# Expanded q through a zeroed DRAM array, sums of exponentials four steps at once, division behind the squares

## The edit

The block diagonal of q is no longer computed on VectorE. Two arrays in DRAM, one for each half of a tile, are zeroed once; a first transfer writes the merged q (128 x 128) on the diagonal blocks of one, and a second one reads the whole array (128 x 2,048) to SBUF. SyncE issues both between the stores of the linear layer. `reduce_p` runs for four steps in one batch, every fourth step, with a fourth buffer of exponentials, and `STEP_MMS` is shared out anew with the same sum of 148. On VectorE the copy of the variance goes to the front of a tile, and the even half's division follows the squares; TensorE's variance matmul moves from step 0 to step 7 of the tile. Weights of column group 14 are loaded in quarters at three points, the fourth quarter first, and the first of the last matmul groups takes its 32 parts in that order; VectorE adds group 14's identity (`eye(14)`) in tile 12 of group 12 instead of behind it.

```diff
-STEP_MMS = (15, 20, 13, 22, 17, 20, 18, 23)
+STEP_MMS = (11, 20, 20, 21, 13, 21, 21, 21)
...
+LAST_AR = max(BY_AR)
+FIRST_U = tuple(range(24, 32)) + tuple(range(24))
...
+    qd_d = dram("qd", [2, 128 * 2048], BF16, "Internal")
...
-                    if h >= 2 and h != 14:
+                    if h >= 2:
...
+                g.wait_ge(s_wqr.h, NQP)
+                for hf in range(2):
+                    s_qz.inc(g.memset(QE[hf], 0.0))
...
-                    g.wait_ge(s_qx.h, 2 * a)
+                    g.wait_ge(s_qd[0].h, 16 * a)
+                    g.wait_ge(s_qd[1].h, 16 * a)
...
                 load_w(13)
+                g.wait_ge(s_vs.h, T)
+                load_quarter(14, 3)
+                g.wait_ge(s_g.h, LAST_AR + 1)
+                load_quarter(14, 0)
+                load_quarter(14, 1)
                 g.wait_ge(s_ga.h, T)
                 g.wait_ge(s_hw.h, T)
-                load_w(14)
+                load_quarter(14, 2)
                 load_w(15)
...
-                    if k == NA - 20:
-                        sy.wait_ge(s_ve.h, 4)
-                        s_c2.inc(sy.dma_start(m["dmask0"], dmask_h.ap()), 16)
-                sy.wait_ge(s_qe.h, T)
-                s_c2.inc(sy.dma_start(m["dmask"], dmask_h.ap()), 16)
-                for k in range(NA, NB - 6):
+
+                def q_out(a, hf):
+                    sy.wait_ge(s_qm.h, 2 * a + hf + 1)
+                    if a >= 1:
+                        sy.wait_ge(s_qx[hf].h, 16 * a)
+                    dst = bass.AP(qd_d.tensor, hf * 128 * 2048,
+                                  [[16 * 2048, 8], [2048 + 128, 16], [1, 128]])
+                    s_qd[hf].inc(sy.dma_start(dst, QM[hf]), 16)
+
+                def q_in(a, hf):
+                    sy.wait_ge(s_qd[hf].h, 16 * (a + 1))
+                    if a >= 1:
+                        sy.wait_ge(s_s.h, 8 * (a - 1) + 4 * hf + 4)
+                    src = qd_d[hf, :].rearrange("(p n) -> p n", p=128)
+                    s_qx[hf].inc(sy.dma_start(QE[hf], src), 16)
+
+                sy.wait_ge(s_qz.h, 2)
+                for hf in range(2):
+                    dst = qd_d[hf, :].rearrange("(p n) -> p n", p=128)
+                    s_zd.inc(sy.dma_start(dst, QE[hf]), 16)
+                sy.wait_ge(s_zd.h, 32)
+                for hf in range(2):
+                    q_out(0, hf)
+                for hf in range(2):
+                    q_in(0, hf)
+                q_moves = []
+                for a in range(T - 1):
+                    q_moves += [(8 * a + 4, q_out, a + 1, 0), (8 * a + 4, q_out, a + 1, 1),
+                                (8 * a + 5, q_in, a + 1, 0), (8 * a + 8, q_in, a + 1, 1)]
+                for k in range(NA, NB):
+                    while q_moves and done_step(k) > q_moves[0][0]:
+                        _, move, a, hf = q_moves.pop(0)
+                        move(a, hf)
+                    if k == NB - 3:
+                        assert not q_moves
+                        sy.wait_ge(s_vm.h, 2 * T)
+                        s_c3.inc(sy.dma_start(m["iota"], iota_h.ap()), 16)
+                        s_c3.inc(sy.dma_start(m["rbb"], rb_d.unsqueeze(0).to_broadcast([128, 15])), 16)
+                        s_c3.inc(sy.dma_start(m["emi"], em_d.unsqueeze(0).to_broadcast([128, 15])), 16)
                     store_z(k)
...
-                        te.wait_ge(s_qx.h, 2 * a + hf + 1)
+                        te.wait_ge(s_qx[hf].h, 16 * (a + 1))
...
-                    if n >= 2 and n % 2 == 0:
-                        reduce_p(n - 2)
-                        reduce_p(n - 1)
+                    if n >= 4 and n % 4 == 0:
+                        for x in range(4):
+                            reduce_p(n - 4 + x)
...
-                            if i == 0 and a >= 2:
-                                var_x(a - 2, 2 * a - 1)
+                            if i == 7 and a >= 1:
+                                var_x(a - 1, 2 * a + 1)
...
-                        if k == FIRST[12] - 1 and c == 16:
+                        if k == FIRST[12] - 1 and c == 28:
...
-                    for c in range(NCH):
+                    for x in range(NCH):
+                        c = x if t else FIRST_U[x]
...
-                    if n >= 3:
-                        sc.wait_ge(s_nd.h, n - 2)
+                    if n >= 4:
+                        sc.wait_ge(s_nd.h, n - 3)
                     for x in range(2):
-                        s_ex.inc(sc.activation(PB[n % 3][:, x * 1024:x * 1024 + 1024], pS[x],
+                        s_ex.inc(sc.activation(PB[n % 4][:, x * 1024:x * 1024 + 1024], pS[x],
                                                AF.Exp, scale=SCALE_Q))
...
-                def expand(a, hf):
-                    if a == 0:
-                        own()
-                    else:
-                        v.wait_ge(s_qm.h, 2 * (a - 1) + 1 + hf)
-                    if a == 1 and hf == 0:
-                        v.wait_ge(s_c2.h, 32)
-                    if a >= 1:
-                        v.wait_ge(s_s.h, 8 * (a - 1) + 4 * hf + 4)
-                    s_qx.inc(v.tensor_tensor(
-                        QE[hf].rearrange("p (j d) -> p j d", j=16),
-                        QM[hf].unsqueeze(1).to_broadcast([128, 16, 128]),
-                        m["dmask" if a else "dmask0"].rearrange("p (j d) -> p j d", j=16),
-                        ALU.mult))
...
                 def squares(a):
                     v.wait_ge(s_fold.h, a + 1)
+                    v.wait_ge(s_xt.h, min(2 * a + 3, 2 * T))
...
                 for a in range(T):
+                    if a >= 2:
+                        variance(a - 2)
                     if a >= 1:
                         extract(2 * a - 1)
                     if a + 1 < T:
                         bounds(a + 1)
-                    if a >= 1:
-                        expand(a, 1)
-                    if a >= 2:
-                        variance(a - 2)
                     if a >= 1:
                         div(2 * a - 1)
                     if a + 1 < T:
...
                                 eye(h)
                             sum_eighth(h, 2 * (a - SUM_AT[h]))
                     extract(2 * a)
-                    if a + 1 < T:
-                        expand(a + 1, 0)
-                    div(2 * a)
                     if a >= 1:
                         squares(a - 1)
+                    div(2 * a)
```

More of the change, by code:

```diff
@@ L212, in build_program @@
     idf_h = nc.inline_tensor(eye, "c_idf")
-    dm = (p[:, None] % 16 == np.arange(16)[None, :]).astype(np.float32)
-    dmask_h = nc.inline_tensor(bf(np.repeat(dm, 128, axis=1)), "c_dmask")
     low = (p % 32 < 16).astype(np.float32)
@@ L258, in build_program @@
         b1 = place(regT, ("qe0", 2048, BF16), ("qe1", 2048, BF16), ("p0", 2048, BF16),
-                   ("p1", 2048, BF16), ("dmask", 2048, BF16), ("vm0", 512, BF16),
+                   ("p1", 2048, BF16), ("p3", 2048, BF16), ("vm0", 512, BF16),
                    ("vm1", 512, BF16), ("e0", 128, F32), ("ou0", 128, F32),
@@ L269, in build_program @@
         b1 = place(b1, ("e1", 128, F32), ("ou1", 128, F32), ("rc", 64, F32))
-        place(b1, ("dmask0", 2048, BF16))
         place(b1, ("x4", 512, F32))
@@ L326, in build_program @@
         QE = [m["qe0"], m["qe1"]]
-        PB = [m["p0"], m["p1"], m["p2"]]
+        PB = [m["p0"], m["p1"], m["p2"], m["p3"]]
         KM = [[m["km00"], m["km01"]], [m["km10"], m["km11"]]]
@@ L362, in build_program @@
         s_q = mk("s_q"); s_qe = mk("s_qe"); s_vq = mk("s_vq"); s_ve = mk("s_ve")
-        s_c2 = mk("s_c2"); s_pz = mk("s_pz")
-        s_km = mk("s_km"); s_vm = mk("s_vm"); s_qx = mk("s_qx"); s_s = mk("s_s")
+        s_qz = mk("s_qz"); s_pz = mk("s_pz"); s_zd = mk("s_zd")
+        s_km = mk("s_km"); s_vm = mk("s_vm"); s_qx = [mk(f"s_qx{i}") for i in range(2)]; s_s = mk("s_s")
         s_ex = mk("s_ex"); s_nd = mk("s_nd"); s_xt = mk("s_xt"); s_tr = mk("s_tr")
         s_xp = mk("s_xp"); s_sh = mk("s_sh"); s_qm = mk("s_qm")
-        s_pp = mk("s_pp")
+        s_pp = mk("s_pp"); s_qd = [mk(f"s_qd{i}") for i in range(2)]
         s_dv = mk("s_dv"); s_mn = mk("s_mn"); s_sx = mk("s_sx"); s_ot = mk("s_ot"); s_fold = mk("s_fold")
@@ L406, in load_w, with load_quarter @@
                     for j in range(4):
-                        s_w[s][j].inc(g.dma_start(slab(h, 8 * j, 8 * j + 8),
-                                                  wt_d[h, :, 8 * j:8 * j + 8, :]), 16)
+                        load_quarter(h, j)
+                def load_quarter(h, j):
+                    s_w[SLOT[h]][j].inc(g.dma_start(slab(h, 8 * j, 8 * j + 8),
+                                                    wt_d[h, :, 8 * j:8 * j + 8, :]), 16)
                 for j in range(4):
@@ L483, in merge @@
                     if a >= 2:
-                        g.wait_ge(s_qm.h, 2 * (a - 1))
+                        g.wait_ge(s_qm.h, 2 * a)
                     s_pp.inc(g.tensor_scalar(out=m["ql"], in0=q_, scalar1=low_, scalar2=None,
```

(57 more changed lines are left out.)

## What the kernel has to compute

```python
# x: 16,384 rows of 4,096
q = einsum('bsD,Ddh->bsdh', x, Wq) + bq          # 128 elements x 32 heads
k, v = x @ Wk + bk, x @ Wv + bv                  # 128 elements each
scores = einsum('bsdh,bse->bsde', q, k) / sqrt(128)
...
x = layernorm(x + attention)
probs = softmax(x @ router_W.T + router_b)       # 15 wide, top 8 kept
h = einsum('btd,erd->bter', x, A)                # 8 experts, rank 16
x = layernorm(x + x @ base_W.T + base_b + 2 * (h * w) @ B)
```

## Baseline

| What | Value |
|---|---|
| time, median of 3 | 1247.51 us |
| profiled execution, its time | 1250.25 us |
| profiled execution, span of the slowest core | 1248.7 us |
| TensorE busy | 1178.3 us (94%) |
| VectorE busy | 803.2 us (64%) |
| ScalarE busy | 443.8 us (36%) |
| GpSimd busy | 302.1 us (24%) |
| matmuls of `scores`, from and to | 518.3 to 899.3 us |

### Profiler output for the unedited kernel

One profiled execution on the slowest core, in us unless ns is written; L12 is line 12 of the kernel. 1 busy time (PEld: TensorE's weight loads), 2 busy tenths in 40 slices (PEclk: granted clock), 3 DMA queues, 4 the chain that ended last, 5 costly groups with the idle time before them and its releaser, 6 DMA issues.

```text
span 1248.7 us, 27268 instructions; the slowest of 8 cores (1239.5 to 1248.7 us)
## 1 busy us (share of the span) xinstructions
PE 1178.3 (94%) x10215; PEld 898.4 (72%) x10236; DVE 803.2 (64%) x1108; ACT 443.8 (36%) x721; POOL 302.1 (24%) x446
## 2 busy tenths in 40 slices
PE   2899999999999999999998999989999989999996
PEld 1677878888888888776666666667789966555553
DVE  0800036959595955587788778877655535889994
ACT  0011111111111100377776767667611100446655
POOL 5100001112020120222422422323100012656661
PEclk9999999999999999999999999999999999999998
DMA  9999999999999994000400310400593065777985
GB/s 141 167 170 167 171 163 173 158 157 167 172 162 175 175 167 76 23 14 15 83 15 14 67 26 15 79 14 14 87 139 57 14 98 124 221 205 219 297 298 203
DMA packets 78897, 153.13 MB, mean 123 GB/s; under 512 B 9648, under 2 KB 36528, under 8 KB 78512
## 3 DMA queue, kind: packets, MB, share of 16 engines
q0 software_dynamic: 24192, 89.26, 45.9%
q1 hardware_dynamic: 54576, 62.12, 17.4%
HBM read 193.41 MB, written 47.19 MB: 193 GB/s over the span
## 4 chain that ended last, share of the span: by engine, by line
PE 46%; DMA 25%; DVE 15%; issue 9%; ACT 2%; POOL 2%; DVEq 0%; SPq 0%; ACTq 0%; another core or an unknown queue 0%; POOLq 0%
PE pF L645 27%; DMA wqs<-wq 14%; DVE wqk L1044 5%; PE pS L688 5%; DMA y<-yo 4%; DMA xT<-xt 3%; PE pF L820 3%; PE pF L640 2%; PE pS L704 2%; PE pN L720 2%; DVE wr L1018 2%; DVE sq L1182 2%; DMA w<-wt 1%; PE pM L841 1%; POOL row L538 1%
## 5 line engine op out<-in xcount | busy, mean ns | idle before, releaser
L645 PE MATMUL pF<-w,xT 128*128 128x256 bf16 x6656 | 774.6, 275 | 31.5 <-DVE w L1009 12.4
L645 PEld LDWEIGHTS pF<-w,xT 128*128 128x128 bf16 x6656 | 643.0, 99 | 152.5 <-issue 75.8
L915 ACT ACTIVATE p<-pS 128x1024 bf16<-128x1024 f32 x256 | 248.0, 1020 | 157.3 <-PE pS L704 156.9
L1044 DVE TENSOR_REDUCE wqk<-wqs 128x64 bf16<-128x2048 bf16 x64 | 144.0, 2281 | 168.3 <-DMA wqs<-wq 168.2
L895 ACT ACTIVATE za<-pF 128x256 bf16<-128x256 f32 x112 | 42.9, 383 | 359.7 <-PE pF L645 359.7
L538 POOL TENSOR_TENSOR row<-tm,row 128x512 bf16<-128x512 f32 x96 | 110.8, 1156 | 95.1 <-DVE tm L1347 86.0
L820 PE MATMUL pF<-w,xT 128*128 128x512 bf16 x512 | 126.3, 380 | 5.2 <-DMA w<-wt 5.0
L1018 DVE TENSOR_REDUCE wr<-w 128x64 bf16<-128x2048 bf16 x36 | 130.7, 3655 | 0.1
L57 POOL DMA_DIRECT2D wqs<-wq x64 | 33.9, 531 | 254.8 <-DVE wqk L1044 246.2
L820 PEld LDWEIGHTS pF<-w,xT 128*128 128x128 bf16 x512 | 49.9, 98 | 60.9 <-issue 6.7
L407 POOL DMA_DIRECT2D w<-wt x60 | 32.3, 557 | 207.8 <-PE pF L645 97.6
(11 more groups left out here) (139 smaller groups left out, 971.9 us busy)
## 6 DMA issues: line engine op xcount, KB each, us to landing
w<-wt POOLq DMA_DIRECT2D x64, 512.0 KB, 15.0
wqs<-wq POOLq DMA_DIRECT2D x64, 512.0 KB, 11.2
y<-y SPq DMA_DIRECT2D x80, 256.0 KB, 7.2
xT<-xt POOLq DMA_DIRECT2D x32, 512.0 KB, 79.6
y<-yo SPq DMA_DIRECT2D x48, 256.0 KB, 3.5
z<-za SPq DMA_DIRECT2D x112, 64.0 KB, 9.3
row<-z SPq DMA_DIRECT2D x16, 448.0 KB, 7.0
z<-zo SPq DMA_DIRECT2D x96, 64.0 KB, 1.5
```

Of the source, the lines that this page charges most:

```text
L645: ins = te.matmul(out[:, 0:HW], xT[:, t, c, :], W[SLOT[h]][:, c, :], start=(c == 0), stop=(kind == "z" and c == NCH - 1))
L915: s_ex.inc(sc.activation(PB[n % 3][:, x * 1024:x * 1024 + 1024], pS[x], AF.Exp, scale=SCALE_Q))
L1044: s_wqr.inc(v.reduce_sum(m["wqk"][:, at_q:at_q + 64], src, axis=AX.X))
```

## A guess before measuring

The prediction took TensorE to bound the attention stage and summed 1247.5 - 14.2 - 3 - 5 + 6 + 2 + 2 = 1235 us, between 1223 and 1247 us, with a chance of 0.87 of within 2%.

## Timing with the edit

The kernel now needs 0.67% more time.

| What | Before | Changed |
|---|---|---|
| time, median of 4 | 1247.44 us | 1255.54 us |
| profiled execution, its time | 1250.25 us | 1254.66 us |
| profiled execution, span of the slowest core | 1248.7 us | 1253.1 us |
| TensorE busy | 1178.3 us | 1173.9 us |
| VectorE busy | 803.2 us | 767.6 us |

The changed kernel is slower: the ratio of its time to that of the kernel before is 1.0067, 95% interval 1.0054 to 1.008, some 8 us. A second comparison gave 1.0054 (1.0037 to 1.0072). Some executions of a program take far longer than the rest, whatever the kernel (1358.36 us once for the kernel before); the ratios leave them out. VectorE has 36 us less to do, but TensorE, which sets the time, waits longer than before: on core 1 the rows of its waits over the whole span add up to 67 us, before to 57 us.

A forecast was written before the change was run, and what follows sets the result against it.

The forecast's parts named there:

- The 14.2 us in which the transpose waits for VectorE's variance copy go: Attention stage, TensorE: with the copy moved to the front and the expansion gone, 8 waits at the transpose vanish, -14.2 us.
- A batch of sums of exponentials for four steps instead of two batches for two gives -3 us: Attention stage, TensorE: 32 batches fewer, at an estimated 0.1 us of switching in each, save 3 us.
- Weights loaded earlier give -5.0 us: Last columns, L820: weights loaded by quarters and earlier remove 5.0 us of waits.
- The stall behind the squares: Step 7, TensorE: variance matmul waits for the even half's division, 0 to 0.9 us in 15 tiles, +6 us.
- The round trip of the expanded q through DRAM: Between tiles: out and back takes some 6 us, about 8 us are available; +2 us for sharing DMA engines with weights.
- Nothing for the stage ahead of attention: Stage computing q and k: the prediction's sum has no term for it.
- 2 us for less clock in a denser TensorE: TensorE: a denser engine may be granted less clock, +2 us.
- 1262 us at the slow end: Slower case: round trip misses step 0 in all 15 tiles by 2 us, plus the full squares stall, about 1262 us.

## Review

### Why the prediction was wrong

The forecast was 1235 us, 12 us faster; the kernel became 8 us slower. The main cause: **the small matmul for the variance was moved into step 7 of the tile, where VectorE has not yet finished the extraction of the sums, the squares and the division, and its waits, 15.2 us on the slowest core where 6 us were forecast, cancel the 14.2 us of waits at the transpose that the change removes.** With that matmul put back in step 0, and VectorE's copy of its result with it, the ratio to the kernel before went from 1.0054 to 1.0067 down to 0.9883, some 21 to 23 us, and the waits vanished. With the gain cancelled, a late load of weights, which the forecast had at nothing, and one late read make the sum positive. The stall alone would not have turned the sign: 15.2 us in place of 6 make the forecast 1244 us.

Point by point:

- *The 14.2 us in which the transpose waits for VectorE's variance copy go.* Right: no such wait is left on any core.
- *A batch of sums of exponentials for four steps instead of two batches for two gives -3 us.* Right in size. Before, a batch of two stretched the way from the scores to the next column matmul from 0.33 us (701.64 to 701.97) to 0.87 us (704.59 to 705.46); after, a batch of four stretches it to 1.32 us (831.03 to 832.35). So 0.99 us stands for 2 x 0.54 us, and over 32 pairs 2.9 us are saved (each length read in one tile).
- *Weights loaded earlier give -5.0 us.* Right: no wait for weights is left behind the attention stage on core 1, where 5.1 us stood before, and from the last scores to the end the kernel takes 341.6 us for 345.8 us.
- *The stall behind the squares costs 0 to 0.9 us in each of 15 tiles, taken as +6 us.* This is the step that failed: the mechanism was right, the term was sized too small. Even the two lengths were near: TensorE got to step 7 8.7 us after the batch of sums (8.5 forecast), VectorE's chain ended 9.6 us after it (9.3 forecast). The forecast's own lengths give 0.8 us in each of 15 tiles, 12 us, but half of that was taken, as if the stall came only now and then. It came in 14 of 15 tiles at 0.9 to 1.4 us, so it measured 15.2 us, not 6. The price was also laid on the division's new place: with the division put back ahead of the squares the waits rose to 43.5 us and the kernel took 1296.7 us. What costs is the place of the matmul, not that of the division.
- *The round trip of the expanded q through DRAM fits into the tile, 2 us for contention.* Half right. Half of the reads landed in 3.5 us or less, and on core 1 all tiles but one waited for none (no core had more than two such waits in that profile). The 6 us estimated for the way out and back stay open, as the trace gives a landing time for the read only. In one tile the read was issued 1.5 us behind a 2 MB load of weights; TensorE waited 5.8 us and then ran the next 13 column matmuls in 2.91 us where they take 1.59 us, mostly at half clock. With the read issued ahead of the load (one number changed) the wait was gone and the attention stage 6.8 us shorter on that core. The Trainium skill ("DMA: Bandwidth & Descriptors", section "Issuing engines are not separate DMA queues") says that transfers issued by different engines run on the same 16 DMA engines and interleave; this trace agrees, with 13.4 us to landing beside the load against a median of 3.5 us.
- *Nothing for the stage ahead of attention.* Wrong by leaving out. The diff puts a wait and two memsets ahead of the load of column group 7, whose sums VectorE takes while it empties the banks of q and k, and the load went out 12 us later. That stage took 66.2 us for 57.8 on core 1. With the load issued ahead of both again it took 57.8 or 57.9 us on all cores, and the ratio fell from 1.0054 or more to 1.0019.
- *2 us for less clock in a denser TensorE.* Not borne out; no run shows it. The granted clock was 1.00 from 520 to 880 us on core 1 with all three costs taken out, 0.99 there in the kernel before with its waits of up to 2.2 us.
- A small cost was not in the sum: the first step of a tile now has only 11 column matmuls, where it had 15, and the scores of the next wait for the exponentials, 4.5 us in all against 0.9. That the new shares are the reason is read from the timeline and was not tested.
- *1262 us at the slow end.* The terms do not add up to it: 15 misses of 2 us and a stall of 13.5 us, on the same gains, give some 1270 us.

The sign would have come out right with the stall at its full length and the other two seen: gains of 14.2 + 3 + 5 = 22 us stand against 15.2 + 8.4 + 5.8 = 29 us on core 1. The 3.6 us more of waits for exponentials and the 3.4 us by which the stage of q and k starts earlier nearly cancel.

### What to carry to other kernels

When two engines run fixed chains against each other, a lag of one behind the other comes in nearly every round (here in 14 of 15); count it in full. When a producer is moved on one engine, look at where its consumer stands on the other: here the same work had waits of 0 or 15 us by the step in which a 0.2 us matmul was placed. An instruction put into an engine's program ahead of a load delays the load by all that it waits for (here by 12 us), so read a diff for what stands behind each new wait.

### What the runs showed that was not expected

- Waits of 1.0 us in each tile left TensorE's granted clock at 1.00 (530 to 790 us on core 1 of the changed kernel). With the division put ahead of the squares, waits of 2.8 us or so a tile brought it to 0.91 to 0.99 in the 40 us stretches from 560 to 800 us on core 0, behind some of them and not behind others: of two like waits, 2.84 and 2.85 us, 26 us apart, one was followed by 11 matmuls in 1.36 us, the other in 2.51 us.
- A read of 512 KB issued 1.5 us behind a 2 MB load of weights landed only after 13.4 us, about when the load had ended (its four parts took 11.8 us as a median). Issued 5.4 us ahead of the load, it landed after 3.6 us. In an earlier tile of the changed kernel a read issued 0.9 us ahead of such a load landed after 5.2 us: being a little ahead was enough.
- Removing the three costs one by one (matmul and copy back in place, weights issued first, read issued first) brought 21 to 23, 4 to 6 and 10 to 12 us by their ratios, but all at once 29 to 31 us, not 36 to 41. The stage ahead of attention is disturbed only in some executions, and its share may be in more than one of the differences; this was not tested.
